# Layer norms of the first five feed-forward tiles one item earlier in a gated MoE plus ternary-weight kernel

**Trace summary.** The page is one execution under the profiler, slowest core; times in us unless marked ns, Lnnn a source line. Parts: engine busy times, 40 slices in busy tenths (PEclk is TensorE's granted clock), DMA queues, the critical chain, the costliest instruction groups (busy, mean ns, idle before and its releaser), DMA issues.

```text
span 410.7 us, 7431 instructions
## 1 busy us (share of the span) xinstructions
PE 387.4 (94%) x2215; PEld 271.7 (66%) x2215; DVE 366.4 (89%) x656; ACT 291.5 (71%) x450; POOL 177.6 (43%) x208
## 2 busy tenths in 40 slices
PE   1998999999999998989999999999999999999893
PEld 1456888888887774656666666666666666667752
DVE  6996678689888989999999999999999999998981
ACT  4547686687785434667887887787887878877970
POOL 0766411014124202044567576576575575532013
PEclk9999999999999999999999999999999999999998
DMA  7769482074000002236346246246156155255242
GB/s 262 255 203 408 138 313 98 1 247 163 2 15 6 7 14 40 38 65 92 81 74 128 68 85 129 60 93 129 42 111 126 40 112 119 52 103 117 51 91 77
DMA packets 48985, 43.67 MB, mean 106 GB/s; under 512 B 42688, under 2 KB 42816, under 8 KB 46912
## 3 DMA queue, kind: packets, MB, share of 16 engines
q1 hardware_dynamic: 44224, 27.11, 23.8%
q0 software_dynamic: 4736, 16.26, 17.4%
HBM read 21.33 MB, written 4.19 MB: 62 GB/s over the span
## 4 chain that ended last, share of the span: by engine, by line
PE 81%; DVE 6%; DMA 4%; issue 3%; ACT 3%; POOL 1%; POOLq 0%; SPq 0%; DVEq 0%; ACTq 0%
PE bank L488 22%; PE bank L609 13%; PE bank L616 12%; PE bank L592 11%; PE bank L585 11%; PE bank L450 10%; DMA stage<-ctx_dram 1%; DVE ct_lo L1002 1%; DMA xs<-x_dram,order 1%; DMA yqT<-yq 1%; PE bank L546 1%; PE bank L553 1%; DVE scratch L1030 1%; ACT y L859 1%; DMA cst<-consts_dram 1%
## 5 line engine op out<-in xcount | busy, mean ns | idle before, releaser
L609 PEld LDWEIGHTS bank<-cst,mT 128*128 128x128 f32 x512 | 66.6, 191 | 12.5 <-ACT y L876 2.3
L609 PE MATMUL bank<-cst,mT 128*128 128x128 f32 x512 | 67.5, 275 | 3.1 <-ACT mT L871 3.1
L616 PE MATMUL bank<-wq,yqT 128*128 128x512 bf16 x240 | 61.1, 379 | 1.0 <-DMA yqT<-yq 1.0
L585 PE MATMUL bank<-wq,xqT 128*128 128x512 bf16 x240 | 61.6, 379 | 0.0
L592 PE MATMUL bank<-wq,xqT 128*128 128x512 bf16 x240 | 61.6, 379 | 0.0
L871 ACT ACTIVATE mT<-bank 128x512 f32<-128x512 f32 x64 | 37.6, 593 | 17.1 <-PE bank L450 17.1
L859 ACT ACTIVATE y<-y,yqs 128x512 int8<-128x512 f32 x56 | 40.2, 718 | 12.3 <-POOL yqs L375 12.3
L391 POOL DMA_INDIRECT out_dram<-res,order x15 | 18.5, 1232 | 67.7 <-DVE res L1360 67.7
L896 ACT ACTIVATE sg<-bank,gate_s 128x512 f32<-128x512 f32 x60 | 41.0, 684 | 7.4 <-PE bank L585 7.3
L876 ACT ACTIVATE y<-bank 128x512 f32<-128x512 f32 x64 | 37.7, 590 | 10.8 <-PE bank L609 10.7
L1226 DVE TENSOR_TENSOR prod<-bank,sg 128x512 f32<-128x512 f32 x64 | 43.5, 680 | 0.6 <-ACT sg L896 0.5
(11 more groups left out here) (162 smaller groups left out, 811.2 us busy)
## 6 DMA issues: line engine op xcount, KB each, us to landing
mixed<-mixed POOLq DMA_DIRECT2D x15, 512.0 KB, 5.7
stage<-ctx_dram SPq DMA_DIRECT2D x4, 1024.0 KB, 7.1
stage<-wgate_dram SPq DMA_DIRECT2D x4, 1024.0 KB, 9.4
stage<-wup_dram SPq DMA_DIRECT2D x4, 1024.0 KB, 4.6
stage<-wdown_dram SPq DMA_DIRECT2D x4, 1024.0 KB, 4.6
yqT<-yq SPq DMA_TRANSPOSE x60, 2.5
cst<-consts_dram SPq DMA_DIRECT2D x1, 274.0 KB, 2.9
xs<-x_dram,order POOLq DMA_INDIRECT x16, 4.0
```

Source lines behind the costliest of these rows:

```text
L585: last = nc.tensor.matmul(ps_gate[:, :], xqT[:, b, c, :], wq[:, 0, c * F + 512 * n:c * F + 512 * (n + 1)], start=(c == 0), stop=(c == DC - 1))
L609: last = nc.tensor.matmul(bank_[:, c * P:(c + 1) * P], mT[:, n % 2, c, :], had, start=True, stop=True)
L616: last = nc.tensor.matmul(ps_down[b][:, :], yqT[:, m, g, :], wq[:, 2, block_ * D:(block_ + 1) * D], start=(m == 0 and g == 0), stop=(m == ...
```

**Starting point.**

| | us |
|---|---|
| median of 3 runs | 414.68 (414.25 to 414.84) |
| the profiled execution | 412.54 |
| its span | 410.7 |
| TensorE busy | 387.4 (94%) |
| VectorE busy | 366.4 (89%) |
| ScalarE busy | 291.5 (71%) |
| GpSimd busy | 177.6 (43%) |

**Reference program.**

```python
def act_quant(x):      # per token
    scale = 128 / clip(max(abs(x), axis=-1), EPS)
    return clip(round(x * scale), -128, 127) / scale

def weight_quant(w):   # ternary
    scale = 1.0 / clip(mean(abs(w)), EPS)
    return clip(round(w * scale), -1, 1) / scale

def xattn(x):          # gated MLP of the token's expert e
    g = silu(x @ ctx[e].T); u = x @ ctx[e].T
    return (g * u) @ ctx[e]

def ffn(x):            # H = 512, I = 2048
    gate = act_quant(x) @ weight_quant(w_gate).T
    up = act_quant(x) @ weight_quant(w_up).T
    return act_quant(fwht(silu(gate) * up)) @ weight_quant(w_down).T

x = x + tanh(g_xattn[0]) * xattn(layernorm(x))     # 4 x 512 tokens
x = x + tanh(g_ffn[0]) * ffn(layernorm(x))
```

**Change tried.** For tiles 0 to 4 each step of the layer norm moves to the item before; tile 5's statistics move from feed-forward tile 3 into item 18, ahead of its lower half `a_lower`. GpSimd does `ffn_scale(2)` ahead of `ffn_factors(0)`, and `ffn_scale(3)` in its turn for item 17. `ln_scale_first` now waits for `factors_set` from tile 2 on. The step count `per` of the loop is adapted.

```diff
--- before.py
+++ after.py
@@ -412,12 +412,12 @@
                 if k in (12, 13):
                     n = ffn_scale(k - 12, n)
                 if k == NI - 3:
+                    n = ffn_scale(2, n)
                     pool.wait_ge(factor_c_set, 1)
                     ffn_factors(0)
+                    ffn_factors(1)
                 if k == NI - 2:
-                    ffn_factors(1)
-                    n = ffn_scale(2, n)
-            n = ffn_scale(3, n)
+                    n = ffn_scale(3, n)
             pool.wait_ge(xn2_set, 3)
             n = ffn_scale(4, n)
             ffn_factors(2)
@@ -827,10 +827,14 @@
                     ln_normalise(0, 0)
                 if k == NI - 3:
                     first_silu(0)
+                if k == NI - 4:
+                    act_e.wait_ge(xq_set, 1)
                     ln_normalise(2, 0)
                 if k == NI - 2:
                     first_silu(2)
-                    ln_normalise(3, 1)
+                    ln_round(3, 1)
+                    act_e.wait_ge(xq_set, 3)
+                    ln_normalise(4, 0)
                 a_upper(k)
                 if w < 3 and i in (1, 2):
                     weight_abs(w, 2 * i - 2)
@@ -838,19 +842,20 @@
                     weight_round(w, 1)
                 if w >= 1 and i == 0:
                     weight_round(w - 1, 3)
-                if k == 13:
+                if k == 12:
                     ln_round(0, 0)
                     ln_normalise(1, 1)
+                if k == 13:
+                    ln_round(1, 1)
                 if k == NI - 4:
-                    ln_round(1, 1)
+                    ln_round(2, 0)
                 if k == NI - 3:
                     first_silu(1)
-                    ln_round(2, 0)
+                    act_e.wait_ge(xq_set, 2)
+                    ln_normalise(3, 1)
                 if k == NI - 2:
                     first_silu(3)
-                    ln_round(3, 1)
-                    act_e.wait_ge(xq_set, 3)
-                    ln_normalise(4, 0)
+                    ln_round(4, 0)
 
             def y_round(t, b, m):
                 q = t * NQ + m
@@ -900,10 +905,7 @@
                         y_round(t_rnd, b_rnd, m)
                     if rounding:
                         y_widen(t_rnd, b_rnd, m)
-                    if isinstance(t, int) and t in (1, 2, 3):
-                        if t == 1 and n == 2:
-                            ln_round(4, 0)
-                    elif xt and n == 0:
+                    if xt and n == 0:
                         ln_normalise(t + 1, 1 - b)
                     elif xt and n == 2:
                         ln_round(t + 1, 1 - b)
@@ -966,7 +968,7 @@
                                          ACT.Copy).then_inc(yT_act_set, 1)
 
             for t in range(1, 4):
-                body(t, t % 2, had_=t >= 2, rnd=t >= 3, rnd_last=False, xt=t >= 3)
+                body(t, t % 2, had_=t >= 2, rnd=t >= 3, rnd_last=False, xt=False)
             with act_e.Fori(2, NT // 2 - 1) as pair:
                 for b in range(2):
                     t = pair * 2
@@ -1212,8 +1214,8 @@
             def ln_scale_first(t, b):
 
                 step = ln_max(t, b, st)
-                if t == 4:
-                    dve.wait_ge(factors_set, 3)
+                if t >= 2:
+                    dve.wait_ge(factors_set, t - 1)
                 ln_clip(b, st, step)
                 ln_reciprocal(t, b)
                 dve.wait_ge(xrec_set, t + 1)
@@ -1265,10 +1267,11 @@
                     dve.wait_ge(gathered[k + 2], 16)
                 if k == 4:
                     dve.wait_ge(gathered[6], 16 * (NT - 6))
+                if k == 12:
+                    ln_scale_first(0, 0)
                 if k == 13:
-                    ln_scale_first(0, 0)
-                if k == NI - 4:
                     ln_scale_first(1, 1)
+                    ln_quantise(0, 0)
                 if k == NI - 2:
                     multiply(0, 0, 1)
                     dve.wait_ge(prod_set, 2)
@@ -1282,7 +1285,6 @@
                     stats(k + 2, b, st, tau_next)
                 if k == NI - 3:
                     weight_clip(2, 2)
-                    ln_quantise(1, 1)
                     multiply(0, 0, 0)
                 if k < NI - 1:
                     update(k - 1, tau=tau_update)
@@ -1290,26 +1292,33 @@
                     dve.wait_ge(item_done, k)
                     normalise(k + 2, b, tau_next)
                 if k == 14:
-                    ln_quantise(0, 0)
+                    ln_quantise(1, 1)
+                if k == NI - 3:
+                    ln_quantise(2, 0)
                 if k == NI - 2:
-                    ln_quantise(2, 0)
-                    ln_scale_first(3, 1)
+                    ln_quantise(3, 1)
+                    ln_scale_first(4, 0)
+                if k == NI - 1:
+                    ln_stats(5, 1, st)
+                    ln_aggregate(5, 1, st)
                 a_lower(k)
                 if k == NI - 1:
                     level_b = st.did(butterfly_part(0, 0, 1, 1))
                     update(k - 1, tau=tau_update)
-                    ln_quantise(3, 1)
+                    ln_quantise(4, 0)
                 if k in (10, 11):
                     dve.wait_ge(item_done, k)
                     ln_stats(k - 10, k - 10, st)
                     ln_aggregate(k - 10, k - 10, st)
-                if k == NI - 4:
+                if k == 14:
                     ln_stats(2, 0, st)
                     ln_aggregate(2, 0, st)
-                if k == NI - 3:
+                if k == NI - 4:
+                    ln_scale_first(2, 0)
                     ln_stats(3, 1, st)
                     ln_aggregate(3, 1, st)
-                    ln_scale_first(2, 0)
+                if k == NI - 3:
+                    ln_scale_first(3, 1)
                 if k == NI - 2:
                     multiply(0, 0, 2)
                     st.wait(level_a)
@@ -1368,8 +1377,6 @@
                         ln_reciprocal(t + 1, o)
                     if ln and n == 3:
                         ln_quantise(t + 1, o)
-                    if isinstance(t, int) and t == 2 and n == 1:
-                        ln_quantise(4, 0)
                     if rnd and n == 0 and gu:
                         y_step = y_max(t - 3, o, 1, (2, 4), s)
                     if bf:
@@ -1479,7 +1486,7 @@
 
             def flags(t):
                 return dict(gu=t < NT, bf=1 <= t <= NT, ym=2 <= t < NT, rnd=3 <= t, fin=4 <= t,
-                            ln=4 <= t < NT - 1, ln2=3 <= t < NT - 2)
+                            ln=4 <= t < NT - 1, ln2=4 <= t < NT - 2)
 
             multiply(1, 1, 0)
             st.wait(level_b)
@@ -1489,7 +1496,6 @@
             st.wait(level)
             st.did(butterfly(0, 2, 0))
             multiply(1, 1, 1)
-            ln_scale_first(4, 0)
             level = st.did(butterfly(0, 2, 1))
             multiply(1, 1, 2)
             st.wait(level)
@@ -1499,7 +1505,7 @@
             for t in range(2, 4):
                 before = st.n
                 body(t, t % 2, st, **flags(t))
-            base, per = st.n, st.n - before + 1
+            base, per = st.n, st.n - before + 2
             with dve.Fori(2, NT // 2 - 1) as pair:
                 for b in range(2):
                     t = pair * 2
```

**After the run.**

| | before | changed |
|---|---|---|
| median of 22 runs | 414.65 us (413.58 to 417.81) | 415.54 us (414.63 to 416.72) |
| the profiled execution | 412.54 us | 415.25 us |
| its span | 410.7 us | 413.4 us |

A forecast was written before the change was run, and what follows sets the result against it. TensorE was taken to set the pace up to 148.9 us, then VectorE's chain of waits to 160.4. Lateness 1.5 + 1.0 - 1.2 = 1.3 us, less 1.16 gained, left about 0.2 us: forecast 414.9 us, range 413.8 to 416.0.

The forecast's parts named there:

- the likeliest case: Whole kernel: time within 0.2% of before, chance 0.62; faster had 0.14, slower 0.24.
- the hand-over: Items to feed-forward tiles, 148.9 to 160.4 us: waits run through VectorE; TensorE waits 1.54 us for `mixed` of tile 0.
- the sum of the prediction: End of the hand-over stretch: 1.3 us of lateness less 1.16 us of removed work, about 0.2 us late.
- lay beside a busy TensorE and gives nothing: Feed-forward tiles 2 and 3: other work moved out of them was claimed to gain no time.
- The new wait for GpSimd's factors in item 17: Tile 4's clip waits for tile 2's factors, ending at 144.81; clip, reciprocal and scale put item 17's lower half 1.5 us late.
- Item 18's lower half 1.3 us late: VectorE's queue in item 18: 1.5 us lateness plus 1.0 for tile 5's statistics, less 1.2 idle time.
- an idle time of 1.21 us: VectorE ahead of item 18's lower half: first gap that could absorb lateness; tile 5's statistics also go there.
- The 1.16 us of tile 4's maximum and scale: Hand-over, 156.29 to 157.45: this VectorE work leaves and is worth its full time, up to the 1.54 us wait.
- the rounding to integers there merely changes its tile: Hand-over, VectorE: rounding to integers remains in the stretch for a different tile; no gain or cost priced.
- the tiles behind pass the lateness on unchanged: Tiles after the hand-over: TensorE sets their pace, so about 0.2 us of lateness carries through.
- The other side that was named: VectorE finds factors ready or makes up the wait in gaps; 1.16 us come through, 413.5 us; faster had chance 0.14.

**Why the time fell in the range and where the steps of the prediction missed.**

**The outcome.** The time, 415.54 us, lies in the range of 413.8 to 416.0, but the kernel became slower by 0.27% where the likeliest case was 414.9 us and no change. The main cause is two new waits in front of TensorE, in two different items: 0.92 us at items 12 to 15, from ScalarE's queue, and 0.85 us at item 18, from VectorE's wait in item 17. The work taken out of the hand-over gives back only 0.49. With the two waits removed together, the layer-norm steps of tiles 0 and 1 one item later again and a column of `xamax` of its own for tile 4, both losses were gone and the kernel came to 0.9990 of the time before (0.9974 to 1.0006), against 1.0027 for the change. The range held the time by its width: the sum of the prediction, +0.2 us, had no term for the larger loss.

**The moves of tiles 0 and 1 inside items 12 to 15.** Here the prediction failed. It priced item 17, item 18 and the hand-over, and said of the work moved out of feed-forward tiles 2 and 3 that it "lay beside a busy TensorE and gives nothing". For the steps that move from one item to the item before it had no term at all, which puts them at nothing without a reason, and the 0.92 us are missing from the sum. Work that gives nothing where it leaves can still cost something where it arrives. In item 12 ScalarE already had two quarters of a weight's absolute values (1.99 us for the second, with the read of the sum). The rounding of tile 0 and the normalising of tile 1, 0.61 + 0.70 us, came behind the second and ahead of item 13's Silu. That put the transposed input of item 14 and the next quarter back by 0.92 us, and TensorE's matmul over the weight sums waits for that quarter. With tiles 0 and 1 put back the step was gone (-0.01 us). With only ScalarE's two steps placed later and VectorE's kept, the transposed input was on time as well, so it is ScalarE's place that makes it. The prediction had followed the waits from 135 us on, and the first of the moved steps land 30 us earlier. The Trainium skill, page "PSUM — Partial Sum Buffer", section "Engine vs sequencer instructions", says that the queues of ScalarE, VectorE and GpSimd are strictly first in, first out. This trace agrees: the Silu of item 13 ran at 108.20 us, right behind the two steps and 3.71 us after item 12's `aT_hi`; it was 2.77 us before the change and 2.76 with ScalarE's two steps placed later.

**The new wait for GpSimd's factors in item 17.** Right, in place and size. The prediction had tile 4's clip wait for the last Silu of tile 0 and the factors behind it, and item 17's lower half start 1.5 us late. VectorE waited 1.81 us for `up_s`, and the lower half came 1.45 us later after its upper half than before. With a separate column of `xamax` for tile 4 alone, which ends the wait, the step from item 17 to item 18 fell from 0.85 to 0.00 us and the loss from 1.28 to 0.47.

**Item 18's lower half 1.3 us late.** Right in kind, too large, and with a path left out. The prediction carried 1.5 us of lateness through VectorE's queue into item 18, added 1.0 us for tile 5's statistics and took off an idle time of 1.21 us. Measured, the queue came 1.26 us late to that idle time (151.60 against 148.37, less the 1.97 us by which item 17 was late already), the statistics with their aggregate took 0.82 (152.42 - 151.60), and 1.26 + 0.82 - 1.21 = 0.87 us. But TensorE was held up earlier, which the prediction doesn't have: it waited 0.56 us in item 17 for that item's lower half and needed longer for the matmuls behind the wait, so item 18's upper half was 0.85 us late before the statistics could matter. The idle time was a wait for that upper half and moved back with it. By the trace the statistics therefore cost 0.02 us and not 1.0, and it is luck that the two paths end so near each other.

**The 1.16 us of tile 4's maximum and scale come back in full.** Half right. They left the stretch, but between item 18's upper half and tile 0's transposes only 0.49 us were gained. The integers of tile 4 had moved up as well, and "the rounding to integers there merely changes its tile" overlooked what tile 4's integers wait for: the transpose of tile 2 out of the same buffer. It can't start until tile 1's first gate product is done, and it landed 2.43 us after its issue, so VectorE stood 0.78 us. With the integers put back into the second stage, on top of the two repairs, the stretch gained 1.32 us, 0.83 more. The Trainium skill, page "DMA: Bandwidth & Descriptors", section "Anatomy of one DMA", puts a fixed cost of about 2.0 us on a DMA of the GpSimd path, most of it spent until the write is confirmed. The 2.43 us here are for a transpose issued from SyncE, another path, and no run here splits them.

**The sum.** Forecast 1.3 - 1.16, about 0.2 us; measured in items 17 and 18 and the hand-over 0.85 - 0.49 = 0.36 us, so two errors there nearly cancelled, which is luck. Nearly all of the difference from the outcome, 1.28 us, is the 0.92 us of items 12 to 15. That the tiles behind pass the lateness on unchanged was right: the distance to the kernel before stays 2.33 us, give or take 0.01, from 161 to 376 us. The other side that was named, the factors being ready in time and 413.5 us, did not occur.

**What stays open.** The two profiled spans differ by 2.7 us, of which the change explains 1.28. Of the rest, 1.05 us lie ahead of item 12 and 0.37 us behind tile 0's transposes, of which 0.29 arise in the last stretch, between 376 and 382 us, where nothing was moved. In the six other kernels tried that stretch adds 0.01 to 0.65 us, in no order that goes with their edits, so it looks like scatter. One profile of the kernel before can't settle it; the starts of the kernels tried spread by 3.0 us (item 0's `aT_hi` from 23.79 to 26.82 us). The 1.28 us alone agree with the ratio.

**What to carry to other kernels.**

When steps move up by one stage, price the first place where they arrive as well as the last one that they leave: list what each engine's queue holds there, and follow what stands behind it to the engine that sets the pace. A step that moves up meets older users of its double buffer, so for every moved write ask which read must be over and which engine or transfer ends it. Small changes are better measured by the distance between fixed landmarks in two traces, which repeated to 0.04 us here, than by spans that start up to 3 us apart. That holds for the stretches in between: up to item 12 and at the very end of the kernel, where nothing that matters differed, the distances scattered by 0.3 and 0.6 us.

**What was not expected.**

Placing ScalarE's rounding of tile 0 and normalising of tile 1 later by half an item turned a loss of 0.92 us into one of 2.10 us. The normalising, 0.80 us of work, left VectorE waiting for 2.25 us and TensorE for 1.35 us: what it cost was set by its place in the queue and by who waited for it, not by its own length.
